# Two-layer attention kernel: the first pair's w rows from ScalarE's queue, relative-position products over 128 rows, the bias fold ahead of v

### What does this kernel compute?

```python
qkv = x.reshape(b, n, dim) @ qkv_w + qkv_b            # n = 32 * 32
attn = einsum('bqc,bkc->bqk', q * SCALE, k)
rel_h = einsum('bhwc,hkc->bhwk', r_q, Rh)
rel_w = einsum('bhwc,wkc->bhwk', r_q, Rw)
attn = softmax(attn + rel_h[:, :, :, :, None] + rel_w[:, :, :, None, :])
out = (attn @ v) @ proj_w + proj_b
...
q = qkv[0] + x_flat @ lora_q_A.T @ lora_q_B.T * SCALING   # layer 2; k and v alike
```

### What was edited?

The first pair's two w loads go out on ScalarE's DMA queue, in ScalarE's program between its last rel units, its last split and the value units. q_parts and tables get 128 rows; GpSimd's memset zeroes the tables' new rows, and ScalarE writes zeros to q_parts' new rows at the start, so the rel products contract over 128 rows. The fold goes between the q/k products and the first value unit, with VectorE's part of it after its third split. Six filler matmuls are added before the first scores of each layer. The h rows of a later pair come in one load of 16 partitions for each variant, where there were two of 8. The adapters' products move from pair 1 to pair 2.

```diff
@@ -78,7 +78,8 @@
 K_SPLITS = 2
 QK_SPLITS = Q_SPLITS + K_SPLITS
 
-CLOCK = ((26, 2, 9), (5, 2, 4))
+READY = 6
+CLOCK = ((26, 2, 9, READY), (5, 2, 4, READY))
 FILL = 128
 
 UNITS = [(n, oc) for n in range(NHALF) for oc in range(NC2)]
@@ -97,7 +98,7 @@
 
 def h_loads(p):
 
-    return 2 * ((p + 1) // 2)
+    return (p + 1) // 2
 
 
 def output_rows(p, n):
@@ -226,6 +227,7 @@
         self.ones_set = sem("ones_set")
         self.k_fixed = sem("k_fixed")
         self.gaps_set = sem("gaps_set")
+        self.padded = sem("padded")
         self.idle_set = sem("idle_set")
         self.folded = sem("folded")
         self.bias_set = sem("bias_set")
@@ -261,7 +263,7 @@
         self.table_rows = sb("table_rows", [QROWS, TABLE])
         self.averages = sb("averages", [CH, 2, CH])
         self.ident = sb("ident", [128, 128])
-        self.tables = sb("tables", [QROWS, 1 + 2 * TABLE], F32R)
+        self.tables = sb("tables", [128, 1 + 2 * TABLE], F32R)
         self.eps = sb("eps", [CH, 1])
         self.warm = sb("warm", [CH, 1])
         self.stats = sb("stats", [CH, NC2, NHALF, 6])
@@ -270,7 +272,7 @@
         self.var_in = sb("var_in", [CH, NC2])
         self.std = sb("std", [CH, NC2])
         self.rstd = sb("rstd", [CH, NC2])
-        self.q_parts = sb("q_parts", [QROWS, PAIRS, N], F32R)
+        self.q_parts = sb("q_parts", [128, PAIRS, N], F32R)
         self.q = [sb(f"q{i}", [128, VARIANTS, 2, N], F32R) for i in range(2)]
         self.k = [sb(f"k{i}", [128, 2, N], F32R) for i in range(2)]
         self.v = sb("v", [128, PAIRS, KTILES, 3 * HD])
@@ -342,7 +344,7 @@
     if j:
         pe.wait_ge(W.lora_added, NC2 * j)
     for c in range(NC2):
-        last = nc.tensor.matmul(t.acc[0][0:CH, C * c:C * (c + 1)], t.lora_a[:, j, CH * c:CH * (c + 1)], t.lora_b[0:4, j, :],
+        last = nc.tensor.matmul(t.acc[1][0:CH, C * c:C * (c + 1)], t.lora_a[:, j, CH * c:CH * (c + 1)], t.lora_b[0:4, j, :],
                                 start=True, stop=True)
     last.then_inc(W.lora_done, 1)
 
@@ -354,7 +356,7 @@
         dve.wait_ge(W.lora_done, j + 1)
         for c in range(NC2):
             dst = t.w[:, c, C * j:C * (j + 1)]
-            nc.vector.scalar_tensor_tensor(dst, t.acc[0][0:CH, C * c:C * (c + 1)], LORA_SCALE, dst, ALU.mult, ALU.add
+            nc.vector.scalar_tensor_tensor(dst, t.acc[1][0:CH, C * c:C * (c + 1)], LORA_SCALE, dst, ALU.mult, ALU.add
                                            ).then_inc(W.lora_added, 1)
     dve.wait_ge(W.lora_added, 3 * NC2)
 
@@ -431,6 +433,12 @@
                           ).then_inc(S.h_first, 16)
 
 
+def place_w(eng, t, S, p, part):
+
+    first = (W_HI, W_LO)[part]
+    eng.dma_start(t.q[p % 2][first:first + SIDE, 0].bitcast(F32), t.w_parts[part][:, p].bitcast(F32)).then_inc(S.rows[p % 2], 16)
+
+
 def sync_layer(nc, sp, t, S, G, scratch, exact):
 
 
@@ -445,16 +453,8 @@
 
     def place_h(p, i):
         for v in range(VARIANTS):
-            for part in range(2):
-                source = scratch["h"][part, :, p - 1].rearrange("(r v e) n -> v r e n", v=VARIANTS, e=2)[v]
-                sp.dma_start(t.q[i][MAIN + KROWS * part:MAIN + KROWS * (part + 1), v].bitcast(F32), source).then_inc(S.h_rows[i][v], 16)
-
-    def place_w(p, i):
-        sp.dma_start(t.q[i][W_HI:W_LO, 0].bitcast(F32), t.w_parts[0][:, p].bitcast(F32)).then_inc(S.rows[i], 16)
-        if p < 2:
-            sp.wait_ge(S.rel_lo, REL_UNITS)
-        sp.dma_start(t.q[i][W_LO:Q_LAST, 0].bitcast(F32), t.w_parts[1][:, p].bitcast(F32)).then_inc(S.rows[i], 16)
-
+            source = scratch["h"][:, p - 1].rearrange("(k v e) n -> v k e n", v=VARIANTS, e=2)[v]
+            sp.dma_start(t.q[i][MAIN:128, v].bitcast(F32), source).then_inc(S.h_rows[i][v], 16)
 
     for p in range(2):
         sp.wait_ge(S.qk_lo, p + 1)
@@ -468,10 +468,9 @@
     place_first_h(sp, t, S, 0)
     sp.wait_ge(S.rel_lo, TABLE_UNITS)
     place_first_h(sp, t, S, 1)
-    sp.wait_ge(S.rel_hi, REL_UNITS)
-    place_w(0, 0)
     sp.wait_ge(S.rows[0], 16 * rows_loads(0))
-    place_w(1, 1)
+    for part in range(2):
+        place_w(sp, t, S, 1, part)
     sp.wait_ge(S.h_first, 16 * 8)
     sp.wait_ge(S.h_stored, 64)
     place_h(1, 1)
@@ -479,7 +478,8 @@
     for p in range(PAIRS):
         if 1 <= p < PAIRS - 1:
             sp.wait_ge(S.s_done, 2 * KTILES * p)
-            place_w(p + 1, (p + 1) % 2)
+            for part in range(2):
+                place_w(sp, t, S, p + 1, part)
             place_q(p + 1, (p + 1) % 2)
             if p == 1:
                 sp.wait_ge(S.qk_lo, QK_SPLITS)
@@ -506,7 +506,7 @@
         else:
             pool.wait_ge(S.rows[0], 16 * rows_loads(0))
         for b in range(2):
-            dst = scratch["h"][part].rearrange("k u (g b n) -> k (u g) b n", g=COLBLOCKS, b=2)[:, :, b]
+            dst = scratch["h"][64 * part:64 * (part + 1)].rearrange("k u (g b n) -> k (u g) b n", g=COLBLOCKS, b=2)[:, :, b]
             src = t.h_parts[part][b::2, 1:PAIRS].rearrange("p u (g n) -> p (u g) n", g=COLBLOCKS)
             pool.dma_start(dst, src.bitcast(F32)).then_inc(S.h_stored, 16)
 
@@ -565,13 +565,18 @@
                                         t.wv[:, w_part, c, :], start=(m == 0), stop=(m == len(PRODUCTS) - 1))
         last.then_inc(S.v_done, 1)
 
+    if "fold" in hooks:
+        hooks["fold"]()
     pe.wait_ge(W.wv_set, 2)
     value_unit(0)
+    if "fold" in hooks:
+        pe.wait_ge(G.bias_set, LAYERS)
     value_unit(1)
 
 
     grid = t.q_parts[:].rearrange("p u (g a b i l) -> p u g a b i l", g=COLBLOCKS, a=HBLOCKS, b=WBLOCKS, i=BLOCK)
     pe.wait_ge(W.table_set, 1)
+    pe.wait_ge(G.padded, PAIRS)
     pe.wait_ge(S.qk_lo, Q_SPLITS)
     pe.wait_ge(S.q_again, Q_SPLITS)
     for u in range(REL_UNITS):
@@ -599,9 +604,8 @@
 
     value_unit(2)
     value_unit(3)
-    if "fold" in hooks:
-        pe.wait_ge(S.v_taken, V_UNITS)
-        hooks["fold"]()
+    pe.wait_ge(S.rel_lo, REL_UNITS - len(REL_BANKS) + 3)
+    keep_clock(clock[3])
 
     def score_unit(p, e, s, dst, stop):
         for n in range(NHALF):
@@ -751,7 +755,11 @@
         act.wait_ge(S.rel_done, u + 1)
         src, high, _ = rel_places(t, u)
         nc.scalar.activation(high, src, ACT.Copy).then_inc(S.rel_hi, 1)
+    act.wait_ge(S.rel_hi, REL_UNITS)
+    place_w(act, t, S, 0, 0)
     split(QK_SPLITS - 1)
+    act.wait_ge(S.rel_lo, REL_UNITS)
+    place_w(act, t, S, 0, 1)
     for u in range(2, V_UNITS):
         take_v(u)
 
@@ -875,6 +883,8 @@
 
     for i in range(QK_SPLITS - 1):
         split(i)
+        if i == 2 and "fold" in hooks:
+            hooks["fold"]()
     for u in range(REL_UNITS):
         src, high, low = rel_places(t, u)
         dve.wait_ge(S.rel_hi, u + 1)
@@ -942,7 +952,7 @@
             if p:
                 dve.wait_ge(S.max_moved, 16 * p)
             nc.vector.tensor_copy(t.max_t[:], t.acc[p % 2][0:2 * KTILES, 0:128]).then_inc(S.max_copied, 1)
-        elif p == 1:
+        elif p == 2:
             if "weights" in hooks:
                 hooks["weights"]()
         elif p == FULL_PAIRS:
@@ -953,8 +963,6 @@
             hooks["last"]()
         if p + 1 < PAIRS:
             spread(p + 1)
-        if p == 0 and "fold" in hooks:
-            hooks["fold"]()
         normalise(p)
         if not exact:
             check_range(nc, t, G, layer, p)
@@ -1083,14 +1091,13 @@
     @block.tensor
     def _(pe):
         def adapters(j):
-            pe.wait_ge(S[0].normalised, 2)
+            pe.wait_ge(S[0].normalised, 2 * NHALF)
             lora_products(nc, pe, t, io[1], W[1], j)
 
         def adapters_taken():
             pe.wait_ge(W[1].lora_added, NC2 * 3)
 
-        hooks = {"fold": lambda: fold_products(nc, pe, t, G), (1, 0): lambda: pe.wait_ge(G.bias_set, LAYERS),
-                 (1, 4): lambda: adapters(0), (1, 5): lambda: adapters(1), (1, 6): lambda: adapters(2), (2, 0): adapters_taken}
+        hooks = {"fold": lambda: fold_products(nc, pe, t, G), (2, 4): lambda: adapters(0), (2, 5): lambda: adapters(1), (2, 6): lambda: adapters(2), (3, 0): adapters_taken}
         tensor_layer(nc, pe, t, S[0], W[0], t.proj_w[0], G, False, CLOCK[0], hooks)
         tensor_layer(nc, pe, t, S[1], W[1], t.proj_w[1], G, False, CLOCK[1], {}, x_moved=S[0].x_moved)
         pe.wait_ge(G.row_checked, 1)
@@ -1099,6 +1106,10 @@
     @block.scalar
     def _(act):
         act.dma_start(t.averages[:], shared["averages"]).then_inc(G.averages_loaded, 16)
+        act.wait_ge(G.idle_set, 1)
+        for p in range(PAIRS):
+            nc.scalar.activation(t.q_parts[QROWS:128, p, :], t.idle[QROWS:128, 0:1].broadcast_to((128 - QROWS, N)), ACT.Copy
+                                 ).then_inc(G.padded, 1)
         scalar_layer(nc, act, t, S[0], W[0], G, False, sums_used=S[1].stats_done)
         scalar_layer(nc, act, t, S[1], W[1], G, False)
 
@@ -1234,7 +1245,7 @@
     def dram(name, shape):
         return nc.dram_tensor(f"scratch_{name}", shape, F32, kind="Internal").ap()
 
-    scratch = {"h": dram("h", [2, 2 * SIDE, PAIRS - 1, N])}
```

(5 more changed lines are left out.)

### What does the profiler show before the change?

One profiled execution on the slowest core, in us unless ns is written; L12 is line 12 of the kernel. 1 busy time (PEld: TensorE's weight loads), 2 busy tenths in 40 slices (PEclk: granted clock), 3 DMA queues, 4 the chain that ended last, 5 costly groups with the idle time before them and its releaser, 6 DMA issues.

```text
span 330.0 us, 4296 instructions; the slowest of 8 cores (325.8 to 330.0 us)
## 1 busy us (share of the span) xinstructions
PE 305.8 (93%) x1625; PEld 162.5 (49%) x1625; DVE 156.9 (48%) x260; ACT 236.0 (72%) x273; POOL 40.9 (12%) x46
## 2 busy tenths in 40 slices
PE   8799998999999999999989895799999999999980
PEld 8768985334444343333267895443333444333220
DVE  1788634422492526360687762442526161813060
ACT  1367534999699999999247652599999999999810
POOL 5744103140210000000005110300000000000000
PEclk9799556999999999999999755699999999999997
DMA  7416876597394959500003487656778787820011
GB/s 162 89 36 107 222 104 116 173 175 130 57 123 82 131 86 129 74 0 0 2 1 62 84 230 95 141 154 91 102 113 108 105 112 105 117 45 0 2 48 56
DMA packets 14267, 31.10 MB, mean 94 GB/s; under 512 B 3320, under 2 KB 5176, under 8 KB 14240
## 3 DMA queue, kind: packets, MB, share of 16 engines
q1 hardware_dynamic: 12416, 24.68, 48.6%
q0 software_dynamic: 1712, 6.01, 5.5%
q10 hardware_dynamic: 112, 0.07, 0.1%
HBM read 7.94 MB, written 6.03 MB: 42 GB/s over the span
## 4 chain that ended last, share of the span: by engine, by line
PE 81%; DMA 5%; DVE 4%; ACT 4%; issue 1%; SPq 1%; POOL 1%; ACTq 0%; DVEq 0%
PE scores L608 33%; PE acc L619 28%; PE scores L596 5%; PE scores L635 4%; DMA q<-split 3%; PE acc L564 2%; DMA x<-in_x 2%; PE acc L596 2%; ACT q_parts L735 2%; PE scores L554 2%; DVE q L865 2%; ACT probs_ring L773 1%; PE scores L718 1%; PE acc L1016 1%; PE acc L345 1%
## 5 line engine op out<-in xcount | busy, mean ns | idle before, releaser
L773 ACT ACTIVATE probs_ring<-scores 128x1024 f32<-128x1024 f32 x192 | 186.0, 1023 | 32.0 <-PE scores L608 32.0
L608 PE MATMUL scores<-q,k 128*128 128x512 f32 x384 | 117.4, 430 | 6.7 <-DMA q<-split 5.5
L608 PEld LDWEIGHTS scores<-q,k 128*128 128x128 f32 x384 | 66.8, 193 | 93.4 <-issue 39.1
L619 PE MATMUL acc<-probs_ring,v 128*32 128x512 f32 x768 | 102.6, 606 | 1.3 <-ACT probs_ring L773 1.3
L893 DVE CAST q<-q 112x2048 fp32r<-112x2048 f32 x36 | 43.9, 1275 | 36.8 <-DMA q<-split 14.9
L898 DVE STREAM_TRANSPOSE turned<-acc 128x512 f32<-128x512 f32 x12 | 8.6, 716 | 88.4 <-PE acc L619 88.4
L619 PEld LDWEIGHTS acc<-probs_ring,v 128*32 128x32 f32 x768 | 15.2, 108 | 37.7 <-issue 32.2
L498 POOL CAST q_parts<-q_parts 32x1024 fp32r<-32x1024 f32 x12 | 12.4, 1034 | 91.0 <-ACT q_parts L735 90.1
L596 PE MATMUL scores<-q_parts,tables 96*128 96x192 f32 x96 | 20.8, 389 | 1.6 <-issue 0.9
L596 PEld LDWEIGHTS scores<-q_parts,tables 96*128 96x128 f32 x96 | 20.0, 301 | 1.9 <-issue 1.0
L554 PE MATMUL scores<-q,split 96*128 96x512 f32 x72 | 18.8, 408 | 1.3 <-DVE q L865 0.7
(11 more groups left out here) (84 smaller groups left out, 167.8 us busy)
## 6 DMA issues: line engine op xcount, KB each, us to landing
q<-split SPq DMA_DIRECT2D x24, 256.0 KB, 5.5
scratch_h<-q POOLq DMA_DIRECT2D x8, 640.0 KB, 6.8
q<-scratch_h SPq DMA_DIRECT2D x80, 64.0 KB
k<-late SPq DMA_DIRECT2D x36, 128.0 KB, 7.8
q<-q_parts SPq DMA_DIRECT2D x12, 256.0 KB, 6.9
q<-q_parts SPq DMA_DIRECT2D x12, 128.0 KB, 7.3
q<-q SPq DMA_DIRECT2D x16, 64.0 KB
x<-in_x SPq DMA_DIRECT2D x4, 192.0 KB, 5.2
```

What stands on the lines that cost most here:

```text
L608: last = nc.tensor.matmul(dst[:, half(n)], t.k[p % 2][:, e, bass.ts(KEY_TILES[s], 128)], t.q[p % 2][:, KEY_TILES[s] % VARIANTS, e, half(n) ...
L619: last = nc.tensor.matmul(t.acc[p % 2][VW * m:VW * (m + 1), :], t.v[:, p, KEY_TILES[s], HD * e:HD * e + VW], probs[:, e, half(n)], start=( ...
L773: nc.scalar.activation(t.probs[n % P_RING][:, e, :], score_buffer(t, m)[:], ACT.Exp, bias=-SHIFT).then_inc(S.exp_done, 1)
```

### How fast was the old version?

| | us |
|---|---|
| median of 3 runs | 332.04 |
| lowest, highest | 331.19, 332.11 |
| profiled execution, its time | 331.77 |
| its span (slowest core, core 5) | 330.0 |
| spans of the other cores | 325.8 to 328.9 |

### What happened to the run time?

The kernel now needs 1.0% more time.

The changed kernel is slower: 335.4 us (median of 6 runs, 333.67 to 368.98) against 331.31 us. In two of the six (363.43 and 368.98 us) the cores of one die ran at a mean granted clock of 0.79 to 0.87, where the other cores had 0.95 to 0.97, and the ratio leaves them out; the median of the other four is 334.6 us. The ratio to the kernel before is 1.0103 (95% interval 1.0072 to 1.0135), some 3.4 us. In the profiled execution (333.67 us) the slowest core is core 3, with a span of 331.9 us against 330.0.

What follows compares the result with a forecast made beforehand. Each layer was held by the first pair's scores waiting for h and w rows in q. Layer 1 +2.6 - 2.0 - 1.0 - 0.7 = -1.1, layer 2 -3.7, together about -4.8 us: 327.3 us, range 323.5 to 332.5 us.

Steps and rivals of the forecast that it cites:

- The late start of the relative-position products: Layer 1: VectorE waits for the moved fold after its third q split, so these products start some 2.6 us late.
- 128 rows hold the clock up through the products: Relative-position products, both layers: 128 rows in place of 96 keep the granted clock up, gaining about 2.0 us each.
- The w loads on ScalarE's own queue: First pair's w loads, no longer behind SyncE's eight h loads: an estimated gain of 1.0 us a layer.
- Six fillers and a warmer clock at the first scores: First scores of each layer: fillers and a warmer clock gain some 0.7 us a layer.
- The strongest other side: Clock falls in relative-position products, layer 1's +2.6 us outweighs w load gaining nothing: about 333.5 us; slower 0.19 in all.

### Why was the prediction wrong?

A gain of 4.8 us was forecast, to 327.3 us; the kernel became 1.0% slower, outside the range of 323.5 to 332.5 us. The relative-position products are the 16 units between the first two value units (v) and the last two.

**Main cause.** The fold of the value bias, moved from behind the last value unit to ahead of the first one. With this move alone the kernel was as slow as with the whole change (ratio 1.0109 against 1.0103), and with the whole change but this move it was faster (0.9940, interval 0.9902 to 0.9979). So the move cost about 3.6 us alone and, by the difference of the two ratios, some 5.4 us within the change, where 2.6 us had been forecast; the rest of the change gained 2.0 us, where the forecast's other terms add up to 7.4. At its old place the fold (3.3 us at half clock) filled a stretch in which TensorE had to wait for the first pair's loads anyway. At the new place TensorE has no such wait, and the fold costs in three ways, which overlap: its own 2.05 us; a gap in VectorE, whose last three q splits, started only after the fold's addition, set a floor of 4.4 to 4.5 us from v's start to the relative-position products where there had been 3.5 us or less; and the granted clock, which fell as the fold ended or within 2 us behind it on all eight cores and made the value units take 4.5 us in place of 2.8.

**The late start of the relative-position products, forecast as +2.6 us: right in size, right in part in its cause.** By the medians of the cores the relative-position products of layer 1 started at 30.95 us in place of 28.45, +2.5 us. The forecast put it to VectorE alone and took this start for the whole cost of the move. With VectorE's part two splits later, four cores started 2.8 to 3.7 us after v's start and four only after 4.2 to 4.8 us, held by TensorE at the lower clock; that kernel had a ratio of 1.0042 (1.0006 to 1.0078). So VectorE's gap was one lower bound on this distance and TensorE's slow value units another, close to it.

**128 rows hold the clock up through the products, 2.0 us in each layer: the step that failed, in layer 1 above all.** The price of the clock was right: four units of products went from 3.4 us at half clock to 2.9 us at full. But layer 1 got 0.4 us (13.01 to 12.64) and layer 2 1.2 us (13.31 to 12.08). Even a clock that never fell couldn't have given 2.0 us: the forecast counted all 16 units at half clock (16 x 0.14 us, which makes 2.2), and in the kernel before the first units already ran at full (the first four of layer 1 took 3.07 us on the slowest core), so that at full clock throughout, 11.4 to 11.5 us, the products gain 1.6 us in layer 1 and 1.9 in layer 2.

With 96 rows the clock fell on all eight cores in both layers and stayed at 0.50. With 128 rows it either didn't fall or came back within the stage. Alone on the kernel before, they gave 12.0 us in both layers; in layer 1 the clock stayed at 1.00 on two of eight cores, and in layer 2, on the core read, it was at 0.50 at 186 to 188 us and at 1.00 from 190 us on. With the whole change but the fold's move the clock stayed at 1.00 in layer 1 on six of eight cores, and the products took 11.46 us there. So in layer 1 the forecast's mechanism was at work where the fold stood at its old place, and what the forecast left out is what the fold does to the clock ahead of the products.

On the profiled core of the changed kernel the clock was 1.00 during its 16 one-column products and 0.50 as they ended, on another core only 2 us later; v took 4.53 us in place of 2.82, and the first six units of relative-position products ran at half clock on the profiled core. With the same products 64 columns wide and VectorE's part two splits later the clock stayed up on five of eight cores, v took 2.92 us there and the relative-position products 11.4 us; with one column and the same place for VectorE's part it stayed up on one.

**The w loads on ScalarE's own queue, 1.0 us a layer: counted twice with the term above.** Shorter relative-position products run ahead of SyncE, which takes 6.7 to 7.4 us to issue eight h loads. With the 128 rows alone the wait behind the products grew from 9.41 to 10.21 us and from 9.57 to 10.91 us, and the kernel's time didn't move (0.9995): on the core read, w went out 14.1 us after the first relative-position product with 96 rows and with 128. The own queue only gives that back: with w on SyncE again, behind the h loads, the waits of the changed kernel rose by 0.7 and 0.8 us. Products and queue together were worth 1.3 us in layer 2 (1.23 and 0.09), where I had added up 3.0.

**Six fillers and a warmer clock at the first scores, 0.7 us a layer: wrong.** The fillers ended at 49.6 us and the scores started at 55.2 us on the profiled core. The clock was 1.00 until 50 us and 0.50 from 52 us on, so the first eight score products ran at half clock again, in 3.6 us. The Trainium skill, page "TensorE: Matmul & The Clock Gate", section "Part 1: The HAM clock gate", says that a monitor sets the clock by how busy TensorE has been recently, and that the throttled state is the default one. The trace agrees: no activity between 49.6 and 55.2 us, and half clock at its end. But standing next to the work isn't enough either: with the fold alone put back the fillers ended 0.7 to 3.2 us before layer 1's first scores, and only two of eight cores ran these at full clock (the first six products in 1.62 us). At the fold the trace agrees less well, and the measurement decides: the profile has TensorE busy for the whole of each us from 26 to 29 us, and the granted clock fell to 0.50 there all the same.

**The strongest other side** was named as the clock falling in the relative-position products as before and the late start outweighing the rest, at 333.5 us; slower had a chance of 0.19 in all. The measured time lies 2 us above it. Its number came near partly by luck. The clock did fall, but at the fold and ahead of the products, and it came back in them; and the w load did gain, 0.7 to 0.8 us a layer, by the run with w back on SyncE. I had seen that the fold at its old place was hidden, and that its new place delays layer 1 by 2.6 us; against that stood gains that each assumed the others away.

**What stays open.** The medians of the stage explain 1.5 us of the loss (2.6 lost in layer 1, 1.1 won in layer 2) and the slowest core's span 1.9 us, while the ratio says 3.4 us. The profiled execution was the fastest of the four that the ratio rests on (333.67 to 335.59 us), and the slowest core isn't the same in all of them. No run tells why the slowest core suffers more than the median one. Nor is it shown why the clock sometimes holds: with the one-column fold ahead of v it stayed up through v on three of 32 cores (four kernels), and with 128 rows the first layer's products kept it on six cores of one kernel and on two of another, which differ in nothing ahead of them but their timing. Whether three splits' delay in VectorE alone, without the fold's products, costs as much wasn't tried. The merged h loads and the adapters in pair 2 weren't tried alone; between layer 1's first scores and layer 2's first product the changed kernel took 0.3 us more (119.4 against 119.1 us), so they hold no large share.

### What carries over to other kernels?

Small work that stands in the shadow of a DMA wait costs little there (in this kernel moving it out cost 3.6 us or more); before moving it, look at what the new place lacks, on each of the engines that take part, and at what the products do to TensorE's clock. Gains in series before one wait may not add up: here a shorter product stage was worth nothing while the queue that issues the last load couldn't keep up (ratio 0.9995 alone, 0.9940 with the load on a second queue, the rest of the change and no move of the fold). When a bundle of edits is judged, the one edit with a sure cost on the path should be priced alone.

### What did the runs show of the hardware?

- Sixteen one-column products (128 or 64 rows, 96 columns of weights) in 2.05 us were followed by a fall of the granted clock from 1.00 to 0.50 on all eight cores of the changed kernel, between the end of the products and 2 us later: the 24 value products behind them took 3.6 to 5.4 us where they had taken 2.82. Over the four kernels with these products ahead of v, the clock fell before the value products ended on 29 of 32 cores. With 64 columns streamed it fell on three of eight.
- Rows of zeros in a product change the clock's course. With 96 rows the relative-position products lost the full clock on all eight cores and stayed at half (13.01 and 13.31 us in the two layers; 13.76 us with the fold ahead of v). With 128, of which 32 were zeros on both sides, and nothing else changed, the clock stayed up on two cores of layer 1 and otherwise came back to full within them (12.04 and 12.05 us; 12.64 us with the fold ahead of v and the rest of the change).
- SyncE took 6.7 to 7.4 us to issue the eight h loads of the first pair on every core of every kernel here, at half and full TensorE clock alike. With w behind them in the same queue, on the core read of the kernel with 128 rows alone, w went out when the last of them had been issued (197.19 us, h issued to 197.15), 1.9 us after the products' end.
